# A two-layer decoder on one core: the second thread of stages set two stages behind the first

### Which function is being tuned?

```python
x = _layernorm(x + L0_attn(x))        # gated linear attention, 4 heads, a scan over time
x = _layernorm(x + L0_xattn(x, ctx))  # cross attention, 16 heads of 16, 77 keys
x = _layernorm(x + L0_ffn(x))         # 8 experts, two of them for each token, hidden size 512
x = _layernorm(x + L1_attn(x))        # self attention, 16 heads, window of 128 on either side
x = _layernorm(x + L1_xattn(x, ctx))  # cross attention, scores clipped at 10000
x = _layernorm(x + L1_ffn(x))         # 8 experts, two of them, with a capacity
```

### Which lines change?

The list of layer 0 and each of layer 1's four lists are put into another order. The stages of each thread keep their order; thread 1's stage i is put behind thread 0's stage i + 2. The short list ahead of layer 1 (`head1`) stays as it was. No stage, buffer or wait is changed.

```diff
+LAG = 2
+
+
+def staggered(order):
+
+    first, second = ([s for s in order if s[1] == p] for p in range(2))
+    out = []
+    for i in range(max(len(first), len(second) + LAG)):
+        out += first[i:i + 1]
+        if i >= LAG:
+            out += second[i - LAG:i - LAG + 1]
+    return out
...
-        order0 = first_layer()
-        order1 = [second_layer(n) for n in range(PAIRS)]
+        order0 = staggered(first_layer())
+        order1 = [staggered(second_layer(n)) for n in range(PAIRS)]
         head1 = lockstep(0, [("mix",), ("mix_rstd",), ("mix_fin",)] + self_head(S1))
```

### What did one profiled run look like?

The page is one execution under the profiler, slowest core; times in us unless marked ns, Lnnn a source line. Parts: engine busy times, 40 slices in busy tenths (PEclk is TensorE's granted clock), DMA queues, the critical chain, the costliest instruction groups (busy, mean ns, idle before and its releaser), DMA issues.

```text
span 1332.3 us, 18936 instructions
## 1 busy us (share of the span) xinstructions
PE 1015.5 (76%) x7654; PEld 690.5 (52%) x7655; DVE 571.4 (43%) x1205; ACT 362.7 (27%) x479; POOL 237.0 (18%) x244
## 2 busy tenths in 40 slices
PE   6889898898821999999957887978887757754910
PEld 4656666666510566566544655647565534443600
DVE  2545526445440222222247546364754630643217
ACT  3344235343400222222103330532323023311200
POOL 0301202103035000000050103013010042102056
PEclk9989999899855999999968979988897877766965
DMA  5010100500077211111120001001000010013776
GB/s 157 5 33 0 36 1 0 190 0 1 1 274 273 77 46 41 47 43 43 39 71 1 5 1 32 1 5 32 1 5 1 1 60 36 1 40 109 206 91 122
DMA packets 61174, 71.08 MB, mean 53 GB/s; under 512 B 12320, under 2 KB 51248, under 8 KB 61104
## 3 DMA queue, kind: packets, MB, share of 16 engines
q1 hardware_dynamic: 51168, 50.80, 12.1%
q0 software_dynamic: 6144, 16.79, 5.5%
q10 hardware_dynamic: 3792, 2.48, 0.7%
HBM read 46.18 MB, written 23.86 MB: 53 GB/s over the span
## 4 chain that ended last, share of the span: by engine, by line
PE 56%; DVE 20%; issue 6%; ACT 5%; POOL 5%; DMA 4%; SPq 3%; another core or an unknown queue 0%; POOLq 0%; DVEq 0%; ACTq 0%
PE ps L1476 9%; PE ps L1205 6%; PE ps L1324 5%; PE ps L1300 5%; DVE sb_arena L695 5%; PE ps L1390 4%; PE ps L1490 4%; DVE sb_arena L699 3%; ACT sb_arena L517 3%; DVE ps L718 3%; SPq L398 2%; PE ps L1441 2%; PE ps L1346 2%; POOL sb_arena L1163 2%; PE ps L1332 2%
## 5 line engine op out<-in xcount | busy, mean ns | idle before, releaser
L1476 PE MATMUL ps<-sb_arena 128*128 x312 | 149.9, 605 | 1.3 <-DVE sb_arena L971 0.3
L517 ACT ACTIVATE sb_arena<-ps 77x2048 f32<-77x2048 f32 (+1 forms) x64 | 118.8, 1874 | 84.8 <-PE ps L1282 41.3
L1078 POOL TENSOR_TENSOR sb_arena<-sb_arena,sb_neghalf 128x2 f32<-128x2 f32 x48 | 36.8, 769 | 534.6 <-DVE sb_arena L661 534.6
L1300 PE MATMUL ps<-sb_arena 32*77 32x256 f32 (+1 forms) x1024 | 102.2, 518 | 19.1 <-issue 10.9
L1205 PE MATMUL ps<-sb_arena,sb_wreg 128*128 128x256 f32 (+1 forms) x512 | 108.9, 365 | 5.0 <-issue 4.3
L1205 PEld LDWEIGHTS ps<-sb_arena,sb_wreg 128*128 128x128 f32 (+1 forms) x512 | 89.9, 197 | 20.4 <-issue 8.7
L724 DVE RECIPROCAL sb_arena<-ps 128x32 f32<-128x32 f32 x24 | 8.6, 357 | 197.8 <-PE ps L1332 196.8
L977 DVE TENSOR_TENSOR sb_arena<-ps,sb_arena 128x512 f32<-128x512 f32 x39 | 27.0, 692 | 145.5 <-PE ps L1476 111.6
L1300 PEld LDWEIGHTS ps<-sb_arena 32*77 32x77 f32 (+1 forms) x1024 | 55.5, 216 | 50.3 <-issue 26.5
L1476 PEld LDWEIGHTS ps<-sb_arena 128*128 128x128 f32 x312 | 56.4, 193 | 46.4 <-issue 44.9
L1105 POOL DMA_INDIRECT rows_in<-sb_xres,sb_scat x64 | 61.9, 967 | 92.7 <-DVE sb_scat L938 59.1
(11 more groups left out here) (202 smaller groups left out, 1671.8 us busy)
## 6 DMA issues: line engine op xcount, KB each, us to landing
sb_arena<-in_m_w SPq DMA_DIRECT2D x24, 512.0 KB
rows_in<-sb_zeros SPq DMA_DIRECT2D x1, 4992.0 KB, 17.4
sb_arena<-rows_in SPq DMA_DIRECT2D x39, 128.0 KB
rows_out<-sb_arena SPq DMA_DIRECT2D x39, 128.0 KB, 1.7
sb_arena<-in_m_w SPq DMA_DIRECT2D x16, 256.0 KB, 2.9
sb_arena<-rows_in SPq DMA_DIRECT2D x8, 384.0 KB, 4.6
rows_out<-sb_arena SPq DMA_DIRECT2D x8, 384.0 KB, 3.5
sb_arena<-in_xT SPq DMA_DIRECT2D x8, 256.0 KB
```

The costliest lines, as they stand in the source:

```text
L517: nc.scalar.activation(dst, src, ACT.Exp).then_inc(S(f"h_PT{p}"), 1)
L1300: ins = mm(bank(p, r)[0:c.keys, a * L:(a + 1) * L], key, b.q[rows_of(r), u // 2 if c.selfattn else u, :], start=(a == 0), stop=False, skip ...
L1476: ins = mm(bank(p, a), slots0[p].xT[:, k, :], weights0(e, a * KC * FH + k * FH, FH), start=(k == 0), stop=(k == KC - 1))
```

### What were the times without the change?

| what | before |
| --- | --- |
| median of the timed runs | 1349.18 us |
| the profiled execution's own time | 1334.14 us |
| its span | 1332.3 us |
| TensorE matmul busy | 1015.5 us (76%) |
| VectorE busy | 571.4 us (43%) |
| ScalarE busy | 362.7 us (27%) |
| GpSimd busy | 237.0 us (18%) |

### What happened to the run time?

Run time went up by 5.5%.

The changed kernel takes 1420.62 us (median of 8 runs, 1416.1 to 1424.0) against 1347.78 us for the kernel before (8 runs, 1332.9 to 1349.7): ratio 1.0551, 95% interval 1.0515 to 1.0587. It is slower, as forecast, but by 73 us where 33 were forecast, and outside the range of 1350 to 1405. Executions of the kernel before differ with the clock that TensorE was granted (1334.2 us at 0.861, 1344.5 at 0.852), and its profile is one of the short ones, so the spans of the two profiles (1332.3 and 1417.2) are 85 us apart and the medians 73.

What follows compares the result with a forecast made beforehand. No engine is full in the attention blocks; TensorE waits in turn for VectorE, ScalarE and the chain between, its queue carrying both threads. Costs 18 + 12 + 8 + 3 less 8 won make 33 us: 1382 us expected, between 1350 and 1405.

Steps and rivals of the forecast that it cites:

- Cross blocks, 18 us forecast: Cross blocks: thread 0's second product waits for its first exponential, thread 1's last exponential for an eviction; 2.2 us, 8 blocks.
- Self attention, 12 us forecast: Self attention: the maxima get a gap of about 1.8 us at either end, partly won back; 3 us, four times.
- the gated stage was priced at 8 us: Gated stage: mix 0 precedes scores 1, its mask stands behind thread 1's tanh and gate; about 2 us, four times.
- Ends of lists, 3 us: Three ends of a list where thread 1 runs on alone, costing 1 us each.
- a gain of 8 us at the normalisations: 8 normalisations: thread 0's split precedes thread 1's last maximum, its normalisation thread 1's residual; about 1 us won at each.
- The way to the other side: Attention blocks and normalisations: the offset fills 28.0 us of split-maxima waits and 8 us without new bubbles; 1317 us; faster 0.18.

### Why the forecast had the side and missed the size

**The main cause, as measured.** Stages of a list mostly alternate between TensorE and another engine, so two stages behind is one TensorE stage behind. In a run of like units (scores and maximum, product and exponential) thread 0's first unit and thread 1's last then have no unit of the other thread to alternate with, and TensorE and the other engine wait for each other in turn. In a cross block the four maxima reach over 9.9 us in place of 5.5 and the four exponentials over 11.9 in place of 7.5. With thread 1 one list stage behind, which leaves those runs paired, the kernel took 1352.7 us (ratio 1.010) where two stages took 1420.6 (1.055); with two stages in the attention blocks alone it took 1410.0 (1.052), with two stages in the scores, maxima and splits alone 1396.9 (1.043). So most of the cost is in the attention blocks, and most of that at the two ends of the runs of maxima: by the two traces 63.5 of the 84.9 us. The other large part, 23.7 us, is in layer 0 outside its cross blocks; one stage everywhere has 21.1 us there too, so it does not come from those holes; beyond the gated stage's waits for its masks its cause was not found. Elsewhere 2.3 us were won.

**The kind of bound was right.** The forecast said that no engine is full there, that each plays its list in order, and that the change only moves who stands ahead of whom. The profiles agree: the same instructions, VectorE 571.4 and 576.4 us busy, ScalarE 362.7 and 360.6.

**The step that failed: every matmul was priced at its old duration.** The forecast's terms were all waits, 41 us of new ones less 8 won back, 33 in all; TensorE's idle time grew by 49.2 us, 16 more. It had no term for the clock, and that is the larger miss. Behind the new holes the granted clock falls (a run of maxima has a mean of 0.64 in place of 0.83), 32 score matmuls take 2.00 us in place of 1.13, and over the whole span the same 7654 matmuls are busy for 35.7 us longer, 24.8 of them in the cross blocks. (These are the two traces, 84.9 us apart; of the 73 us between the medians, 49.2 us of idle time would leave about 24 to the clock, an estimate.) That the clock is cause and not company is shown by keeping TensorE at work on constants in the holes ahead of those scores: the changed kernel then fell from 1420.6 to 1387.4 us (from 1.0551 to 1.0352 of the kernel before), with 39.6 us of matmuls added, its own matmuls 39.1 us shorter, and the time without work of its own no shorter (374.3 for 366.0 us). The Trainium skill, page "TensorE: Matmul & The Clock Gate", section "A second HAM failure mode: psum-queue depth-cycling", tells of a kernel whose TensorE idles briefly between groups of matmuls and goes back and forth between the clock's two levels. The trace agrees: around holes of 1.5 us the score matmuls of a cross block change between the two levels.

**The terms, one by one,** from the two traces, the clock included:
- Cross blocks, 18 us forecast: 39.4 us from first scores to the end of the output projection (25.8 in layer 0, 13.6 in layer 1). Only 14.6 us of it are idle time of TensorE, 24.8 are slower matmuls. The forecast charged the gap between the exponentials; it left out that the maxima too get a hole at either end, and that the matmuls behind it are slow.
- Self attention, 12 us forecast: 24.1 us, first scores to the cross block's first scores, 6.3, 10.3, 4.0 and 3.5 us in the four pairs. Here it is the waits that were put at half: 23.2 us are idle time.
- The rest of layer 0, where the gated stage was priced at 8 us: 23.7 us, 13.6 of idle time and 10.1 of slower matmuls, among them the 32 with 512 columns, 16.8 to 17.0 us in place of 14.0 in pairs 1 and 2. The mix does wait for its mask, as forecast, but eight times and not four, 16.4 us. Putting the gated stage alone back to one stage took these waits away and gave 4.8 us (1362.7 to 1358.0 us). The rest is not the price of two stages: with one stage everywhere this part of layer 0 is 21.1 us longer than before and the 512-column matmuls take 16.2 us in pair 1. Nor did keeping TensorE at work in the holes of the maxima shorten it (26.2 us longer than before).
- Ends of lists, 3 us, and a gain of 8 us at the normalisations: with two stages left only at projections, routers, ends of lists and the normalisations behind the gated stage the kernel took 1358.0 us against 1352.7 with one everywhere. No gain shows in this; the normalisations behind the attention blocks were not tried by themselves.

**The way to the other side.** The forecast named the 28.0 us in which TensorE waits for the split maxima as what the offset might fill. It filled about half: 3.2 us are left, but the first products now wait 12.6 us for the transposed split, one step further on (1.3 before). And the waits for maxima, exponentials and masks that came with it are larger. The kernel with one stage, which sets thread 0's split ahead without new holes in the runs of maxima, won nothing from it (31.3 us of that wait), since thread 1's transpose stands ahead of thread 0's products.

**What stays open.** With one stage behind, the order on TensorE is nearly that of before, and still 15.8 us of its 20.5 us more of span are TensorE's busy time, at a granted clock of 0.853 for 0.861, nearly all in layer 0 outside its cross blocks. The new hole of up to 1.7 us ahead of thread 1's scores in the gated stage may be part of it, which was not tested; what slows the 512-column matmuls was not found.

### What carries over to other kernels?

Two threads that alternate on in-order queues should not be shifted by a whole unit of the engine they share: that opens a hole at both ends of every run, and the price is paid per run (5.5% here; less than one unit cost 1.0%, no shift was fastest). When a change opens holes on TensorE, price the matmuls behind them at the lower clock level too: here slower matmuls cost half to three quarters of what the added idle time did (about 24 by the medians, 35.7 by the traces, to 49.2 us). Ahead of building such an order, write out each engine's queue and look for two units of the same thread with nothing of the other between them.

### What was not expected of the hardware?

- Matmuls that nobody reads made a kernel faster by 33 us (1420.6 to 1387.4; about 27 by the ratios 1.0551 and 1.0352): 328 of them, 39.6 us, in the holes of the maxima, which raised the mean granted clock from 0.838 to 0.877, above the 0.861 of the kernel before.
- Around holes of 1.5 us in a cross block the score matmuls were found at the lower level: 32 in 1.13 us ahead of the first hole, in 2.00 us behind the second, and in 1.13 us again with constants multiplied in the holes.
